# Context and output product issued ahead of the transposes of the probabilities

## What was changed

In each slot the output product and the context are now issued between the score and the transposes of the probabilities. The transpose of the reciprocals becomes a function of its own and stays behind the transposes.

```diff
@@ -519,7 +519,14 @@
                         pe.matmul(ctx_acc[DH * h:DH * (h + 1), :], v_use[:, c, col:col + DH],
                                   probsT[:, step % 2, h, c * P:(c + 1) * P],
                                   start=(c == 0), stop=(c == NT - 1), tile_position=(0, DH * h))
-                pe.wait_ge(rinv_ready, due(graph, STEPS, step + 1))
+
+            def turn_reciprocals(b, i):
+                if (i - PV_LAG) % GROUP:
+                    return
+                graph, k = ago(b, i, PV_LAG)
+                if not exists(graph):
+                    return
+                pe.wait_ge(rinv_ready, due(graph, STEPS, k // GROUP + 1))
                 pe.transpose(rinv_ps, rinv_wide[:], ident[:]).then_inc(pv_made, 1)
 
             def out_product(b, i):
@@ -545,9 +552,10 @@
                             if r == turn_slot:
                                 turn_weights(n, w)
                     scores(b, i)
+                    out_product(b, i)
+                    context(b, i)
                     turn(b, i)
-                    context(b, i)
-                    out_product(b, i)
+                    turn_reciprocals(b, i)
                     for j, part in PLAN.get(r, []):
                         job(graph, j, part)
                     if starting(graph) and r == BIAS_SLOT:
```

## What the kernel has to compute

```python
def _gcn_layer(x, adj, W, b):
    support = jnp.einsum('bnf,fh->bnh', x, W)
    return jnp.einsum('bnm,bmh->bnh', adj, support) + b
...
scores = jnp.einsum('bhqd,bhkd->bhqk', q, k) * SCALE
mask = (adj_matrix + bond_matrix)[:, None, :, :]
scores = scores * mask
attn = jax.nn.softmax(scores, axis=-1)
ctx = jnp.einsum('bhqk,bhkd->bhqd', attn, v)
ctx = ctx.transpose(0, 2, 1, 3).reshape(b, seq_len, EMBED_DIM)
return jnp.einsum('bse,fe->bsf', ctx, Wo) + bo
...
x = _layernorm(x + _L0_gnn_ref(x, adj, ...), axis=-1)
x = _layernorm(x + _L1_gnn_ref(x, adj, adj, ...), axis=-1)
```

## The kernel as it stood

| | |
|---|---|
| median of 3 runs | 1261.74 us (1259.59 to 1262.08) |
| profiled execution | 1261.02 us, span 1259.2 us |
| TensorE matmul busy | 1180.9 us (94%) |
| VectorE busy | 938.1 us (75%) |
| ScalarE busy | 796.4 us (63%) |
| granted TensorE clock, mean | 0.994 of full speed |
| TensorE's share of the chain that ended last | 80% |
| wait of ScalarE's copies for the transposes, in total | 118.5 us |

### Its profile

The page is one execution under the profiler, slowest core; times in us unless marked ns, Lnnn a source line. Parts: engine busy times, 40 slices in busy tenths (PEclk is TensorE's granted clock), DMA queues, the critical chain, the costliest instruction groups (busy, mean ns, idle before and its releaser), DMA issues.

```text
span 1259.2 us, 30352 instructions
## 1 busy us (share of the span) xinstructions
PE 1180.9 (94%) x10706; PEld 999.8 (79%) x10706; DVE 938.1 (75%) x2607; ACT 796.4 (63%) x1764; POOL 330.4 (26%) x906
## 2 busy tenths in 40 slices
PE   7789999999999999999999999999999999999987
PEld 5668887888788888887888788887887888888865
DVE  3547777777777777778777777787777777777786
ACT  3256666666666666666666666666676666666676
POOL 3103132231322323132231322323122231322131
PEclk9989999999999999999999999999999999999999
DMA  5290937729185490936729186490946729275480
GB/s 180 39 186 23 160 74 120 132 45 163 55 137 108 67 182 21 156 81 111 142 40 163 53 139 113 64 184 14 159 86 95 158 34 159 61 119 85 58 145 18
DMA packets 91589, 130.02 MB, mean 103 GB/s; under 512 B 7336, under 2 KB 42288, under 8 KB 91440
## 3 DMA queue, kind: packets, MB, share of 16 engines
q1 hardware_dynamic: 91440, 128.09, 57.8%
HBM read 44.18 MB, written 8.39 MB: 42 GB/s over the span
## 4 chain that ended last, share of the span: by engine, by line
PE 80%; DVE 10%; issue 3%; ACT 3%; DMA 3%; SPq 0%; POOL 0%; DVEq 0%; POOLq 0%; ACTq 0%
PE job L372 40%; PE turn L495 14%; PE ctx_ps L519 10%; PE score L479 8%; PE ctx_ps L537 4%; PE ctx_ps L523 2%; DVE masked L685 2%; PE job L451 1%; DVE xn L861 1%; DMA q_stack<-q_l 1%; DVE hids_l L808 1%; PE job L418 1%; ACT hid L600 1%; DMA mask<-in_adj 1%; DVE stats L843 1%
## 5 line engine op out<-in xcount | busy, mean ns | idle before, releaser
L585 ACT ACTIVATE probs<-masked,shift 128x512 f32<-128x512 f32 x512 | 367.2, 717 | 75.9 <-POOL shift L919 75.8
L685 DVE CUSTOM_DVE_ANT_0 masked<-score,mask 128x512 f32<-128x512 f32 x512 | 349.8, 684 | 11.2 <-PE score L479 7.8
L919 POOL TENSOR_SCALAR shift<-rowmax 128x1 f32<-128x1 f32 x512 | 109.6, 215 | 773.8 <-DVE rowmax L685 765.6
L495 PE MATMUL turn<-ident,probs 128*128 128x128 f32 x2048 | 307.6, 273 | 0.9 <-DVE probsT L698 0.6
L571 ACT ACTIVATE probsT<-turn 128x512 f32<-128x512 f32 x384 | 228.9, 596 | 122.2 <-PE turn L495 118.5
L495 PEld LDWEIGHTS turn<-ident,probs 128*128 128x128 f32 x2048 | 254.4, 140 | 51.4 <-issue 2.2
L479 PE MATMUL score<-k_stack,q_stack 128*128 128x512 f32 x512 | 216.9, 424 | 9.2 <-DMA q_stack<-q_l 5.9
L827 DVE TENSOR_TENSOR prod_l<-job,prod_h 128x512 fp32r<-128x512 f32 x96 | 66.4, 691 | 116.8 <-ACT prod_h L610 116.8
L519 PE MATMUL ctx_ps<-probsT,v_use 128*32 128x128 f32 x4096 | 138.4, 276 | 0.7 <-ACT probsT L571 0.7
L610 ACT ACTIVATE prod_h<-job 128x512 fp32r<-128x512 f32 x96 | 57.4, 598 | 120.9 <-PE job L372 120.9
L519 PEld LDWEIGHTS ctx_ps<-probsT,v_use 128*32 128x32 f32 x4096 | 104.0, 109 | 22.2 <-issue 18.6
(11 more groups left out here) (102 smaller groups left out, 2419.0 us busy)
## 6 DMA issues: line engine op xcount, KB each, us to landing
adj_in<-in_adj SPq DMA_DIRECT2D x16, 1024.0 KB, 6.0
mask<-in_adj SPq DMA_DIRECT2D x64, 256.0 KB, 7.5
k_stack<-k_h SPq DMA_DIRECT2D x64, 256.0 KB, 5.6
k_stack<-k_l SPq DMA_DIRECT2D x64, 256.0 KB, 8.3
q_stack<-q_h SPq DMA_DIRECT2D x64, 256.0 KB, 9.8
q_stack<-q_l SPq DMA_DIRECT2D x64, 256.0 KB, 11.3
x_in<-in_x SPq DMA_DIRECT2D x16, 512.0 KB, 8.0
v_use<-v_new SPq DMA_DIRECT2D x32, 256.0 KB, 5.7
```

Source lines behind the costliest of these rows:

```text
L495: last = pe.transpose(turn_ps[k % 2][:, c * P:(c + 1) * P], probs[:, k % 4, c * P:(c + 1) * P], ident[:])
L585: act.activation(probs[:, k % 4, :], masked[:, k % MASKED, :], ACT.Exp, bias=shift[:, h:h + 1], scale=SCORE_SCALE, accum_out=rowsum[:, ste ...
L685: dve.tensor_tensor_reduce(masked[:, i % MASKED, :], score_ps[i % 2][:], mask[:, t, :], 1.0, float(np.finfo(np.float32).min), ALU.mult, AL ...
L919: pool.tensor_scalar(shift[:, h:h + 1], rowmax[:, h:h + 1], -SCORE_SCALE, None, ALU.mult).then_inc(shift_ready, 1)
```

## Timing with the edit

The edit cost 1.3% of the run time.

The changed kernel takes 1277.91 us (median of 4 runs, 1277.40 to 1278.71) against 1261.26 us for the kernel before (4 runs): 16.6 us more, a ratio of 1.0134 with a 95% interval of 1.0117 to 1.0152.

The account below looks back on a forecast made before the run. The prediction took TensorE, busy for 94% of the span, to bound the kernel. Context slots added nothing and product waits 4.8 us, rounded down to 3.5 us, giving 1265 us with a range of 1257 to 1270 us.

Parts of the forecast that it names:

- the output product's wait: Output product: one in four waits for `ctxT` from VectorE, 0.3 us each; 4.8 us in all, rounded down to 3.5 us.
- the context's slot costs the same in either order: Context slot on TensorE: score, context and transposes take 1.77 us in all, whether context or transposes come first.
- the drain of 0.17 us: First weight load of the context: 0.17 us idle, read as the last transpose's drain, expected behind the score instead.
- The rounding: Output product: 4.8 us of loss rounded down to 3.5 us for graphs where VectorE is earlier.
- nothing is won or lost: Context slot: moving the context ahead of the transposes leaves 1.77 us in either order, a change of nothing.
- ScalarE's delay: ScalarE in context slots: gets its bank about 1.1 us later, but its next task for a job waits for TensorE anyway.
- The rival that saved the drain: Contexts: 0.17 us doesn't return behind the score, saving 21.8 us; 1243 us with waits. Chance of faster by over 0.2%: 0.2.

## Afterwards

### Why the prediction was wrong

The prediction was 1265 us, 3.5 us more than before; the measured time is 1277.9 us, 16.6 us more. The direction held and the size did not. The direction came from one term, the output product's wait, and that term is only half of the loss; the other half came from two things that the prediction put at nothing.

A graph's attention runs in 32 slots, numbered 0 to 31, each from the start of one score to the start of the next. TensorE makes a context in slots 1, 5, 9 and so on, and an output product in slots 2, 6, 26 and 30. `y` is the sum of output product and residual, `ctxT` the context that has been divided by its row sums; VectorE makes both.

**Main cause.** Moving the context and the product ahead of the transposes took away the time in which VectorE had finished what they need. With TensorE's order left exactly as changed, and only VectorE's making of `y` and `ctxT` moved ahead of its masking, the kernel took 1270.0 us, 7.9 us less than the changed one: the waits of the context and the product went, and 0.33 us a graph (5.2 us) came back as a wait of slot 5's score for that masking. With the old order in slots 5, 6, 9 and 30 of a graph, and the new one in all others, it took 1263.2 us, 14.7 us less than the changed one. By the starts of the scores, a graph loses 0.35 us in slot 5 (context behind `y`), 0.38 us in slot 30 and 0.09 us in slot 6 (product behind `ctxT`), 0.15 us in slot 12 and 0.05 us in slot 16, and nothing elsewhere. The totals below are over all 16 graphs of the traces.

**Right: the context's slot costs the same in either order, where nothing is waited for.** The prediction put the drain of 0.17 us (idle time of the weight loads ahead of the context) behind the score instead of behind the transposes and came to 1.77 us either way. Measured are 1.82 us, with 0.06 us given back at the job's first matmul. Seven of eight context slots a graph changed by at most 0.02 us. The terms were less exact than their sum: the context starts 0.32 us behind the score, not 0.40 us, and the transposes take 0.49 us, not 0.36 us. The Trainium skill, TensorEngine Tiling (Array Packing), Key Properties, says that changing the tiling mode, not just the tile, drains TensorE. The traces agree: idle time of 0.17 us stood between whole-array transposes and the 32-column context matmuls, 0.24 to 0.25 us stands between the score and them now, and 0.20 us behind them in both kernels.

**Right in kind, small in size: the product's wait for `ctxT`.** It was forecast at 0.3 us in one product of four, then rounded down from 4.8 to 3.5 us in all. It is 0.38 us a graph in slot 30, 6.2 us in all, and slot 6 adds 0.09 us a graph, 1.8 us in all. With the product moved alone, the kernel took 1273.8 us and slot 6 lost 0.43 us a graph: it was as late as slot 30 and only covered by slot 5's new wait. So two products in four were late, not one. The rounding had no row behind it.

**Failed step: "nothing is won or lost" for the context.** The prediction priced the matmuls and the drain but not what the context waits for. One of its waits asks that VectorE has read the last output product out of the PSUM bank that both share. In slot 5 VectorE did so from 0.22 to 0.64 us behind the score's start; the context used to start 0.87 us behind it and was now free to start after 0.32 us. That costs 0.35 us a graph, 5.2 us in all. With the context moved alone the kernel took 1268.6 us, and this slot had 0.35 us of its loss.

**Failed step: ScalarE's delay was called free.** The prediction said that ScalarE gets the transposes later but that its next task for a job waits for TensorE anyway. Behind six of the eight context slots nothing was lost by it. In slots 9 and 13 ScalarE also splits `x`, and the delay ran on: behind slot 9 its list was 0.14 to 0.16 us late, VectorE and GpSimd behind it were 0.15 us late, and slot 12's job waited longer, 0.15 us a graph, 2.1 us in all. With slots 5, 6, 9 and 30 in the old order this loss was gone; with only VectorE's work moved earlier, which took the waits of slots 5, 6 and 30 away, it stayed. Behind slot 13 slot 16 lost 0.05 us a graph, 0.8 us in all. The last link to slot 12 is that GpSimd's subtraction holds VectorE's cast. No run changed that alone, but in graphs 2 to 14 of all six traces the cast ends 0.28 us behind the subtraction, and in graph 1, where the subtraction is over earlier, slot 12 loses nothing although the delay is there too. The Trainium skill, GPSIMD Engine Reference, Key points, says that GpSimd shares its SBUF interfaces with VectorE and contends with instructions in a 2-port mode or with two SBUF inputs. The traces fit this: the cast from SBUF to SBUF took 0.43 us alone and 0.51 or 0.68 us beside the subtraction.

**The rival that saved the drain didn't come about.** It gave 1243 us if the 0.17 us didn't return behind the score. The gap returned, at 0.24 to 0.25 us, and the time went the other way.

### What to carry to other kernels

A total wait near zero ahead of a piece of work says that its inputs come early enough where it stands, and not that there is slack: before moving it ahead of other work, compare when each of its waits is fulfilled (buffer releases as much as inputs) with the new start, slot by slot. Where an engine runs through a fixed list, the work between a producer's signal and its consumer is the cover, and taking it out hands the whole lateness to the first engine that asks. Waits in a row cover each other, so the parts of a change don't add up: here 12.9 us with the product moved alone and 7.6 us with the context moved alone, but 16.9 us with both.

### What was unexpected of the hardware

VectorE's cast of 128x512 from SBUF to SBUF took 0.43, 0.51 or 0.68 us, by how far it lay beside a subtraction on GpSimd, and wherever it was lengthened it ended 0.28 us behind that subtraction's end. A start of the subtraction 0.15 us later made TensorE wait 0.15 us longer in each of graphs 2 to 14, though the cast itself began 0.03 us earlier.
